# Routing weights of the last four expert units spread over rows by DMA instead of selection products

## The chip, the cores and the metric

The kernel runs on the 8 cores of one Trainium2 chip. Each core takes one of 8 sequences of 256 tokens; there is no traffic between cores. The metric is the device time of one execution in microseconds (us), on the slowest core. A comparison of two kernels uses several runs of each.

## What is computed

Two transformer blocks over x of 256 x 128 per core. The change lies in the feed-forward part of the first block, a mixture of 32 experts of width 64, of which each token uses 8, plus one shared expert that all tokens use:

```
scores   = sigmoid(h @ gate_w.T)                       # 256 x 32
combine  = scores of the chosen 8 experts of each token / their sum, else 0
for e in 32 experts:
    out += combine[:, e, None] * (silu(h @ wg[e].T) * (h @ wu[e].T)) @ wd[e].T
out += (silu(h @ shared_gate.T) * (h @ shared_up.T)) @ shared_down.T
x = x + gb * out
```

The second block (linear attention, then slots with two softmaxes) begins with a norm of this x, so it needs the whole sum.

## The kernel before, in words

Each engine runs a list of instructions that is written by hand; semaphores order the lists against each other. An engine takes its list strictly in order, so an instruction that waits holds all that is behind it on that engine.

In the expert stage everything is held transposed: 128 rows are two experts of 64 hidden features (a pair), 256 columns are the tokens. The shared expert is pair 0. UNITS groups the pairs: unit 0 is pair 0, units 1 to 8 are two pairs each, so a tile of a unit is 128 x 512. For each unit u the engines do in turn:

- TensorE, `project_unit(u)`: gate and up projections. For precision every product is three (`exact`, L293): the high part of the weights by the high part of h, the low part by the high, the high by the low. That is 12 products of 128 x 256 for a unit, into LA or LB, halves of the PSUM tile SQ.
- ScalarE, `silu(u)` (L909), writes sg. For units 0 to 3 ScalarE also copies the up half, and GpSimd multiplies (`gated`, L357); from unit EARLY = 4 on VectorE multiplies sg by the up half out of PSUM (`gated`, L556). The result is su.
- TensorE, `weights(u)` (L1229): the routing weights of a unit's four experts must stand on 64 rows each. ct2 holds the transposed table, 128 rows by 256 tokens: 32 rows of high parts, 32 of low parts, and zeros. A product of sel, a matrix of zeros and ones, by ct2 picks the high and the low row of an expert, adds them and puts the sum on its 64 rows, in the PSUM tile LC. Two products for a unit, one for each pair.
- VectorE, `weigh(u)` (L567): aw = su * LC.
- ScalarE, `unit_high(u)` (L925): aw_hi, the high part of aw.
- GpSimd, `low(u)` (L364): aw_lo = aw - aw_hi, for units 0 to 6; VectorE does it for units 7 and 8 (L648).
- TensorE, `down(u)` (L295 to L298) and `down_last(u)` (L1238, L1241, units 7 and 8): six products that add the unit to U in PSUM.

The order of TensorE's list, by unit: project(u), then weights(u - 1), then down(u - 4), with two sets of transposes for the next block between (L1294, L1302); at the end down of units 5 and 6 and `down_last` of 7 and 8. VectorE's is gated(u), weigh(u - 1). ScalarE's is silu(u), high(u - 2), except that high(6) stands ahead of silu(8). aw, aw_hi and aw_lo have three buffers, su four, sg two. When unit 8 is added, VectorE forms xt from U (L653), and the second block starts.

The table comes from VectorE's routing code: L612 writes the high part of the weights to c2, L613 the plain weight to PSUM, L616 the low part to c2; TensorE transposes c2 (L1269), and VectorE copies the result to ct2 (L635). SyncE's queue (SP) issues the loads at the start (L303 to L313), waits for the output and stores it (L316).

Of the kernel before, what the change touches and what calls it, by code (L numbers as in the profile page):

```python
# [16 lines left out]
ALU = mybir.AluOpType  # L17
# [4 lines left out]
P = 128  # L22
# [12 lines left out]
EARLY = 4  # L35
TOPK, GROUPS, TOPG = 8, 8, 4
# [29 lines left out]
def network(nc, A, out):  # L66
    with ExitStack() as ctx:
# [147 lines left out]
        sg, su, aw, comb, sl = room(raw, [(2, 2 * S), (SU, 2 * S), (AW, 2 * S), (SC, S), (SC, D)])  # L215
        disp, hid = room(raw, [(T, SLOTS), (HC, SLOTS)])
# [83 lines left out]
        with nc.Block() as block:  # L300
            @block.sync
            def _(sp):
# [17 lines left out]
            def _(pool):  # L320
# [13 lines left out]
                def later_constants():  # L334
# [3 lines left out]
                    nc.gpsimd.memset(c2[:, :, 2:4, :], 0.0).then_inc(s["sel"], 1)  # L338
# [64 lines left out]
                for u in range(1, len(UNITS) - 2):  # L403
                    low(u)
# [3 lines left out]
                pool.wait_ge(s["aw_lo_last"], 2)  # L408
# [8 lines left out]
            def _(dve):  # L417
# [140 lines left out]
                def weigh(u):  # L558

                    dve.wait_ge(s["wb"], u)  # L560
# [33 lines left out]
                def route_experts():  # L594
# [18 lines left out]
                    nc.vector.tensor_tensor(cw[:, :, :], w[:, :, :], share, ALU.mult).then_inc(s["route"], 1)  # L613
                    dve.wait_ge(s["route"], 20)
# [20 lines left out]
                nc.vector.tensor_copy(ct2[:, :], M[:, 0:S]).then_inc(s["ct"], 1)  # L635
                weigh(1)
# [4 lines left out]
                weigh(len(UNITS) - 2)  # L641
                gated(len(UNITS) - 1)
                weigh(len(UNITS) - 1)

                for u in range(len(UNITS) - 2, len(UNITS)):
# [3 lines left out]
                                            ALU.subtract).then_inc(s["aw_lo_last"], 1)  # L649

# [365 lines left out]
            def _(pe):  # L1016
# [216 lines left out]
                def down_last(u):  # L1233
# [5 lines left out]
                    pe.wait_ge(s["aw_lo_last"], u - len(UNITS) + 3)  # L1239
# [5 lines left out]
                def down(u):  # L1245
                    pe.wait_ge(s["aw_lo"], u + 1)
# [18 lines left out]
                pe.wait_ge(s["c_lo"], 1)  # L1265
                pe.wait_ge(s["ex"], 1)
# [226 lines left out]
```

## Time and profile before

| what | value |
|---|---|
| median of 3 runs | 92.94 us (92.80 to 93.41) |
| the execution that was profiled | 92.95 us |
| its span on the slowest core, first to last instruction | 91.1 us (core 3) |
| spans of the 8 cores | 89.5 to 91.1 us |
| granted clock of TensorE, core 3 | 1.000 |

A span is shorter than the time of its execution, since what lies around the program's own instructions is not in it. In the rows below a time is counted from the span's start. A timeline row is start, length, engine, line, operation, tiles, shape and count; where like instructions follow each other without a pause they share a row, whose length runs from the first one's start to the last one's end. A bracket gives the idle time ahead of the row and what ended it. PE is TensorE, DVE VectorE, ACT ScalarE, POOL GpSimd, SPq SyncE's queue. Buffer numbers are left out of names: ct is ct2, and a "moe" that is written by L556 or L567 is su or aw, which use the room of the expert weights once these are split.

### The profile page before, as it was taken

To read this page: it belongs to the slowest core of one execution; us is meant where nothing else is said; L and a number is where in the kernel's file an instruction comes from. 1 tells how busy PE (TensorE), PEld (TensorE's weight loads), DVE (VectorE), ACT (ScalarE), POOL (GpSimd) and SP (SyncE) were. 2 spreads that over 40 slices of the span, in tenths; PEclk is the share of its full clock that TensorE was granted. 3 is DMA by queue.
4 is the path that set the end of the run, shared out by engine and by line. 5 is a ranking of instruction groups with operands and counts; after the bars stand their busy time and mean duration, and the time that the engine had idled before them with its cause. 6 is when DMAs were issued, how large, how long until landed. Compare 5 with 4: busy or idle time off the path is not lost. (4 is left out here: it accounts for less than half of the span.)

```text
span 91.1 us, 1800 instructions; the slowest of 8 cores (89.5 to 91.1 us)
## 1 busy us (share of the span) xinstructions
PE 82.8 (91%) x637; PEld 71.1 (78%) x637; DVE 56.3 (62%) x167; ACT 56.3 (62%) x122; POOL 46.4 (51%) x48
## 2 busy tenths in 40 slices
PE   5799999899998999999999999999996999999920
PEld 5689687586653578999999999898895869699910
DVE  4071489999968376886486587668794667501140
ACT  4292668699989683799378975847034832992000
POOL 7537948879999933478969657430002800000000
PEclk9999999999999999999999999999999999999999
DMA  0979999993000000000000000000000000000010
GB/s 21 232 199 306 284 315 358 322 342 113 0 0 7 7 0 0 0 0 0 7 0 0 0 0 0 0 0 7 0 0 4 4 0 0 7 0 0 0 57 1
DMA packets 2171, 5.90 MB, mean 65 GB/s; under 512 B 241, under 2 KB 1010, under 8 KB 2162
## 3 DMA queue, kind: packets, MB, share of 16 engines
q1 hardware_dynamic: 2018, 5.66, 20.7%
q10 hardware_dynamic: 144, 0.13, 0.4%
q8 instruction: 5, 0.08, 0.4%
q14 instruction: 4, 0.03, 0.1%
HBM read 5.66 MB, written 0.13 MB: 64 GB/s over the span
## 5 line engine op out<-in xcount | busy, mean ns | idle before, releaser
L349 POOL TENSOR_TENSOR moe_lo<-moe,moe_hi 128x1152 fp32r<-128x1152 f32 (+1 forms) x6 | 15.0, 2497 | 2.7 <-DVE h_lo L627 2.5
L1025 PE MATMUL ps_sq<-ones 128*128 128x128 f32 x68 | 11.8, 328 | 1.0 <-DVE ones L486 1.0
L1025 PEld LDWEIGHTS ps_sq<-ones 128*128 128x128 f32 x68 | 10.6, 237 | 1.8 <-DVE ones L486 1.0
L364 POOL TENSOR_TENSOR aw_lo<-moe,aw_hi 128x512 fp32r<-128x512 f32 (+1 forms) x7 | 8.4, 1217 | 2.9 <-ACT aw_hi L925 2.9
L295 PE MATMUL ps_sq<-h_hi,moe_hi 128*128 128x256 f32 x34 | 9.9, 291 | 0.0
L431 DVE TENSOR_REDUCE nm<-ps_sq 128x4 fp32r<-128x1024 f32 x8 | 9.5, 1219 | 0.3 <-PE ps_sq L1044 0.3
L298 PE MATMUL ps_sq<-h_lo,moe_hi 128*128 128x256 f32 x34 | 9.7, 285 | 0.0
L296 PE MATMUL ps_sq<-h_hi,moe_lo 128*128 128x256 f32 x34 | 9.6, 281 | 0.0
L815 ACT ACTIVATE pt<-ps_lc 128x512 f32<-128x512 f32 x12 | 6.5, 597 | 1.6 <-PE ps_lc L1070 1.0
L925 ACT ACTIVATE aw_hi<-moe 128x512 fp32r<-128x512 f32 (+1 forms) x9 | 5.4, 607 | 2.8 <-DVE moe L567 1.8
L295 PEld LDWEIGHTS ps_sq<-h_hi,moe_hi 128*128 128x128 f32 x34 | 6.4, 189 | 0.1
L298 PEld LDWEIGHTS ps_sq<-h_lo,moe_hi 128*128 128x128 f32 x34 | 6.4, 188 | 0.0
L296 PEld LDWEIGHTS ps_sq<-h_hi,moe_lo 128*128 128x128 f32 x34 | 6.4, 189 | 0.0
L413 POOL TENSOR_TENSOR w_lo<-late,w_hi 128x512 fp32r<-128x512 f32 x1 | 1.3, 1295 | 9.9 <-ACT xn L991 9.9
L567 DVE TENSOR_TENSOR moe<-moe,ps_lc 128x512 f32<-128x512 f32 x8 | 5.3, 683 | 1.4 <-PE ps_lc L1229 1.3
L342 POOL CAST moe_hi<-moe 128x1152 fp32r<-128x1152 f32 x4 | 4.6, 1141 | 2.7 <-DMA moe<-in_moe 2.7
L909 ACT ACTIVATE moe<-ps_sq 128x512 f32<-128x512 f32 (+1 forms) x9 | 5.1, 567 | 1.0 <-POOL moe L357 1.0
L556 DVE TENSOR_TENSOR moe<-moe,ps_sq 128x512 f32<-128x512 f32 x5 | 3.4, 684 | 2.7 <-ACT moe L909 2.7
L357 POOL TENSOR_TENSOR moe<-moe 128x512 f32<-128x512 f32 (+1 forms) x4 | 4.6, 1154 | 0.6 <-ACT moe L915 0.6
L1070 PE MATMUL ps_lc<-qs,ks 25*128 25x256 f32 x24 | 3.7, 316 | 0.3 <-ACT g_mag L863 0.3
L1070 PEld LDWEIGHTS ps_lc<-qs,ks 25*128 25x128 f32 x24 | 2.4, 183 | 2.0 <-DVE qs L436 1.3
L295 PE MATMUL ps_u<-aw_hi,moe_hi 128*128 128x256 f32 x13 | 3.7, 288 | 0.0
(356 smaller groups left out, 236.6 us busy)
## 6 DMA issues: line engine op xcount, KB each, us to landing
moe<-in_moe SPq DMA_DIRECT2D x5, 576.0 KB, 12.2
late<-in_late SPq DMA_DIRECT2D x1, 768.0 KB, 13.3
mods<-in_mods SPq DMA_DIRECT2D x1, 640.0 KB, 8.5
moe<-in_moe SPq DMA_DIRECT2D x1, 384.0 KB, 15.3
mid<-in_mid SPq DMA_DIRECT2D x1, 337.5 KB, 9.4
qkv<-in_qkv SPq DMA_DIRECT2D x1, 193.5 KB, 3.4
first<-in_first SPq DMA_DIRECT2D x1, 129.0 KB, 3.5
x<-in_x ACTq DMA_DIRECT2D x1, 128.0 KB, 3.7
```

The costliest lines, as they stand in the source:

```text
L295: nc.tensor.matmul(dst, w_parts[0], x_parts[0], start=start, stop=False, skip_group_check=skip)
L296: nc.tensor.matmul(dst, w_parts[1], x_parts[0], start=False, stop=False, skip_group_check=skip)
L298: return nc.tensor.matmul(dst, w_parts[0], x_parts[1], start=False, stop=stop, skip_group_check=skip)
L349: nc.gpsimd.tensor_tensor(chunk(moe_lo, c), chunk(moe, c), chunk(moe_hi, c).bitcast(F32), ALU.subtract).then_inc(s["moe_lo_p"], 1)
L364: nc.gpsimd.tensor_tensor(aw_lo[:, u % AW, 0:n], aw[:, u % AW, 0:n], aw_hi[:, u % AW, 0:n].bitcast(F32), ALU.subtract).then_inc(s["aw_lo"], 1)
L431: nc.vector.tensor_reduce(rows.bitcast(F32R), LONG[jp].rearrange("p (j t k) -> p j t k", j=2, t=T), AX.X, ALU.max, negate=True).then_inc(s ...
L567: nc.vector.tensor_tensor(aw[:, u % AW, :], su[:, u % SU, :], LC[:, u % 2 * 512:(u % 2 + 1) * 512], ALU.mult).then_inc(s["aw"], 1)
L815: nc.scalar.activation(pt_units[u % 6][k].rearrange("p n k -> p (n k)"), st_banks[u][:, k * 512:(k + 1) * 512], ACT.Exp, scale=ATTN_SCALE) ...
L909: nc.scalar.activation(sg[:, u % 2, 0:n], LONG[u % 2][:, 0:n], ACT.Silu).then_inc(s["silu"], 1)
L925: nc.scalar.activation(aw_hi[:, u % AW, 0:n], aw[:, u % AW, 0:n], ACT.Copy).then_inc(s["aw_hi"], 1)
L1025: nc.tensor.matmul(bank[:, 0:P], ones[:, :], ones[:, :], start=True, stop=True)
L1070: last = nc.tensor.matmul(st_banks[u][:, k * 512 + t * S:k * 512 + (t + 1) * S], ks[r, g, t * P:(t + 1) * P], qs[r, g, :], start=True, sto ...
```

## The change

For units 5 to 8 (SENT = 5) the selection products go. VectorE writes the plain weight a second time, into the third block of c2 (which was zero before), so the transposed table has the 32 weights in full on rows 64 to 95. VectorE copies these 32 rows to ct, room in the SBUF tile us. When that is done (semaphore ct at 2), SP issues 16 DMAs, one for each of the 16 experts: each reads one row of ct, 1 KB in one partition, 64 times, and writes it to 64 rows of a 128 x 512 buffer. There are four such buffers, one for each unit, in room of mods (two), vaug and pt_last that is no longer used. The DMAs of a unit count on one of the semaphores moe0 to moe3, which the loads of the weights had used. `weigh(u)` of these units waits for that count and reads its weights from SBUF, not from LC.

The low parts of units 5 and 6 go from GpSimd to VectorE, so VectorE does units 5 to 8. TensorE waits for ct at 2 before it transposes the slots into M, which the copy reads. SP's new DMAs stand ahead of the two stores.

```diff
+SENT = 5
...
+        ct = us[:, 0, :]
+        sent = [flat(mods[:, 4 * n:4 * n + 4, :]) for n in range(2)] + [vaug[:, T * P:T * P + 2 * S], flat(pt_last[:, :, :])]
...
+                sp.wait_ge(s["ct"], 2)
+                for u in range(SENT, len(UNITS)):
+                    for n in range(4):
+                        e = 4 * (u - 1) + n
+                        half = slice(n % 2 * I, (n % 2 + 1) * I)
+                        sp.dma_start(sent[u - SENT][half, n // 2 * S:(n // 2 + 1) * S], ct[2 * E + e:2 * E + e + 1, :].unsqueeze(1).to_broadcast([1, I, S])
+                                     ).then_inc(s[f"moe{u - SENT}"], 16)
                 for t in range(T):
                     sp.wait_ge(s["x_new"], 5 + t)
...
-                for u in range(1, len(UNITS) - 2):
+                for u in range(1, SENT):
                     low(u)
...
-                    dve.wait_ge(s["wb"], u)
+                    if u < SENT:
+                        dve.wait_ge(s["wb"], u)
+                    else:
+                        dve.wait_ge(s[f"moe{u - SENT}"], 16 + 4 * 16)
...
+                    by = LC[:, u % 2 * 512:(u % 2 + 1) * 512] if u < SENT else sent[u - SENT]
+                    nc.vector.tensor_tensor(aw[:, u % AW, :], su[:, u % SU, :], by, ALU.mult).then_inc(s["aw"], 1)
...
+                    nc.vector.tensor_tensor(c2[:, :, 2, :], w[:, :, :], share, ALU.mult).then_inc(s["c_all"], 1)
...
+                nc.vector.tensor_copy(ct[2 * E:3 * E, :], M[2 * E:3 * E, 0:S]).then_inc(s["ct"], 1)
...
-                weigh(len(UNITS) - 2)
-                gated(len(UNITS) - 1)
-                weigh(len(UNITS) - 1)
...
+                low(SENT)
+                weigh(SENT + 2)
+                low(SENT + 1)
+                gated(SENT + 3)
+                weigh(SENT + 3)
+                low(SENT + 2)
+                low(SENT + 3)
...
-                    if u == len(UNITS) - 1:
-                        weights(u - 1)
-                        project_unit(u)
-                        weights(u)
-                    elif u > EARLY:
+                    if u > EARLY:
                         project_unit(u, halves=((0, 1) if u != EARLY + 2 else (1,)))
                         if u == EARLY + 1:
                             weights(u - 2)
-                        weights(u - 1)
-                        if u == EARLY + 1:
+                            weights(u - 1)
                             project_unit(u + 1, halves=(0,))
                     if u == EARLY:
 
+                        pe.wait_ge(s["ct"], 2)
```

VectorE's list at the end of the stage, before, from gated(6) on (L556 is gated, L567 weigh, L648 low, L653 the use of the sum; ps_lc is where the selection products put the weights):

```order
L556 TENSOR_TENSOR moe<-moe,ps_sq 128x512 [waits s_aw,s_u_ps,s_silu]
L567 TENSOR_TENSOR moe<-moe,ps_lc 128x512 [waits s_aw_lo,s_su,s_wb]
L556 TENSOR_TENSOR moe<-moe,ps_sq 128x512 [waits s_aw,s_u_ps,s_silu]
L567 TENSOR_TENSOR moe<-moe,ps_lc 128x512 [waits s_aw_lo,s_su,s_wb] x2
L556 TENSOR_TENSOR moe<-moe,ps_sq 128x512 [waits s_aw,s_u_ps,s_silu]
L567 TENSOR_TENSOR moe<-moe,ps_lc 128x512 [waits s_aw_lo,s_su,s_wb]
L648 TENSOR_TENSOR aw_lo<-moe,aw_hi 128x512 [waits s_down,s_aw_hi] x2
L653 SCALAR_TENSOR_TENSOR pt<-ps_u,gcol,pt 128x256 [waits s_x1t,s_down]
```

The same place now (L566 is gated, L583 weigh, L663 low, L676 the use of the sum):

```order
L566 TENSOR_TENSOR moe<-moe,ps_sq 128x512 [waits s_aw,s_u_ps,s_silu]
L583 TENSOR_TENSOR moe<-moe,mods 128x512 [waits s_aw_lo,s_su,s_moe0]
L566 TENSOR_TENSOR moe<-moe,ps_sq 128x512 [waits s_aw,s_u_ps,s_silu]
L583 TENSOR_TENSOR moe<-moe,mods 128x512 [waits s_aw_lo,s_su,s_moe1]
L663 TENSOR_TENSOR aw_lo<-moe,aw_hi 128x512 [waits s_down,s_aw_hi]
L583 TENSOR_TENSOR moe<-moe,vaug 128x512 [waits s_aw_lo,s_su,s_moe2]
L663 TENSOR_TENSOR aw_lo<-moe,aw_hi 128x512 [waits s_down,s_aw_hi]
L566 TENSOR_TENSOR moe<-moe,ps_sq 128x512 [waits s_aw,s_u_ps,s_silu]
L583 TENSOR_TENSOR moe<-moe,pt_last 128x512 [waits s_aw_lo_last,s_su,s_moe3]
L663 TENSOR_TENSOR aw_lo<-moe,aw_hi 128x512 [waits s_down,s_aw_hi] x2
L676 SCALAR_TENSOR_TENSOR pt<-ps_u,gcol,pt 128x256 [waits s_x1t,s_down]
```

The four weighs of units 5 to 8 wait for DMA counts (moe0 to moe3) where they waited for products (wb), and two low parts have come in ahead of gated(8).

SP's queue before, behind the loads of weights:

```order
L306 DMA moe<-in_moe 128x768
L312 DMA rows_in<-in_bqkv 1x384
L313 DMA bln_b<-in_bln 128x128
L316 DMA out<-x 128x128 [waits s_x_new] x2
L300 UNCONDITIONAL_BRANCH [waits s_stored]
```

The same place now:

```order
L309 DMA moe<-in_moe 128x768
L315 DMA rows_in<-in_bqkv 1x384
L316 DMA bln_b<-in_bln 128x128
L322 DMA mods<-us 64x1x256 [waits s_ct]
L322 DMA mods<-us 64x1x256 x7
L322 DMA vaug<-us 64x1x256 x4
L322 DMA pt_last<-us 64x1x256 x4
L326 DMA out<-x 128x128 [waits s_x_new] x2
L303 UNCONDITIONAL_BRANCH [waits s_stored]
```

Sixteen DMAs of 64 x 256 stand between the last load and the stores; only the first waits.

## Rows read from the trace of the kernel before

**Rows 1.** The page: its first line, and the chain that ended last by engine.

```profile
span 91.1 us, 1800 instructions; the slowest of 8 cores (89.5 to 91.1 us)
...
PE 19%; DVE 8%; issue 1%; ACT 1%; DVEq 0%
```

**Rows 2.** Windows, core 3: length, busy of PE, PEld, DVE, ACT, POOL, PEclk, DMA.

```profile
49.40:54.85 5.45, 5.45 (x49) 5.45 (x48) 3.17 (x5) 4.86 (x10) 3.60 (x4) 1.00 0.00 0
54.85:58.40 3.55, 3.55 (x33) 3.55 (x31) 2.76 (x4) 2.62 (x4) 1.81 (x3) 1.00 0.00 0
```

**Rows 3.** Timeline of TensorE in the expert stage.

```profile
45.06 0.60 PE L1294 MATMUL ps_m<-ident,slot_n 128*128 128x128 f32 x4
...
49.52 0.40 PE L1229 MATMUL ps_lc<-ct,sel 128*128 128x256 f32 x2
...
49.75 0.28 PE L295 MATMUL ps_u<-aw_hi,moe_hi 128*128 128x256 f32 x1
...
58.28 0.40 PE L1241 MATMUL ps_u<-aw_lo,moe_hi 128*128 128x256 f32 x2
```

**Rows 4.** Timeline of VectorE in the expert stage.

```profile
42.07 0.22 DVE L613 TENSOR_TENSOR ps_m<-w,ps_m 128x64 f32<-128x64 f32 x1
...
43.71 0.42 DVE L635 CAST ct<-ps_m 128x256 fp32r<-128x256 f32 x1 [1.09 <-PE ps_m L1269]
45.02 1.29 DVE L567 TENSOR_TENSOR moe<-moe,ps_lc 128x512 f32<-128x512 f32 x2 [0.89 <-PE ps_lc L1229]
...
50.99 0.68 DVE L567 TENSOR_TENSOR moe<-moe,ps_lc 128x512 f32<-128x512 f32 x1
52.66 0.69 DVE L556 TENSOR_TENSOR moe<-moe,ps_sq 128x512 f32<-128x512 f32 x1 [0.99 <-ACT moe L909]
53.27 1.28 DVE L567 TENSOR_TENSOR moe<-moe,ps_lc 128x512 f32<-128x512 f32 x2
55.13 0.69 DVE L556 TENSOR_TENSOR moe<-moe,ps_sq 128x512 f32<-128x512 f32 x1 [0.59 <-ACT moe L909]
55.91 0.69 DVE L567 TENSOR_TENSOR moe<-moe,ps_lc 128x512 f32<-128x512 f32 x1
56.60 1.41 DVE L648 TENSOR_TENSOR aw_lo<-moe,aw_hi 128x512 fp32r<-128x512 f32 x2
58.72 0.48 DVE L653 SCALAR_TENSOR_TENSOR pt<-ps_u,gcol,pt 128x256 f32<-128x256 f32 x1 [0.71 <-PE ps_u L1241]
```

**Rows 5.** Timeline of ScalarE at the end of the expert stage.

```profile
53.98 0.63 ACT L925 ACTIVATE aw_hi<-moe 128x512 fp32r<-128x512 f32 x1 [0.56 <-DVE moe L567]
54.52 0.58 ACT L909 ACTIVATE moe<-ps_sq 128x512 f32<-128x512 f32 x1
55.94 1.34 ACT L925 ACTIVATE aw_hi<-moe 128x512 fp32r<-128x512 f32 x2 [0.84 <-PE ps_u L298]
```

**Rows 6.** Timeline of GpSimd, the low part of unit 4.

```profile
50.95 1.29 POOL L364 TENSOR_TENSOR aw_lo<-moe,aw_hi 128x512 fp32r<-128x512 f32 x1 [0.69 <-ACT aw_hi L925]
```

**Rows 7.** Timeline of SyncE's queue: the last two loads and the stores.

```profile
7.68 0.43 SPq L312 DMA_DIRECT2D rows_in<-in_bqkv  x1
8.15 0.35 SPq L313 DMA_DIRECT2D bln_b<-in_bln  x1
87.18 0.82 SPq L316 DMA_DIRECT2D out<-x  x2
```

**Rows 8.** DMA issues of the whole span: KB each, median us from issue to landing.

```profile
out<-x SPq DMA_DIRECT2D x2, 64.0 KB, 1.6
```

**Rows 9.** Windows, core 3, half a microsecond of the loads; columns as in rows 2.

```profile
20.00:20.50 0.50, 0.50 (x5) 0.33 (x6) 0.50 (x1) 0.50 (x1) 0.50 (x1) 1.00 1.06 415
```

**Rows 10.** DMA view of core 0, 22.5 to 23.5 us: GB/s in 40 slices, packets, queue.

```profile
GB/s 0 20 41 20 0 0 20 41 21 20 20 21 20 20 21 20 20 20 21 20 41 21 20 0 20 0 20 20 20 21 21 20 20 41 21 21 20 20 20 20
DMA packets 50, 0.02 MB, mean 20 GB/s; under 512 B 11, under 2 KB 50, under 8 KB 50
...
q1 hardware_dynamic: 50, 0.02, 7.6%
```

More of the change, by code:

```diff
@@ L337, in later_constants @@
                     nc.gpsimd.memset(proc[:, :, D:D + 1], 1.0).then_inc(s["sel"], 1)
-                    nc.gpsimd.memset(c2[:, :, 2:4, :], 0.0).then_inc(s["sel"], 1)
+                    nc.gpsimd.memset(c2[:, :, 3:4, :], 0.0).then_inc(s["sel"], 1)
                 def expert_high(c):
@@ L407, in _ @@
                 pool.wait_ge(s["se_hi"], 2)
-                pool.wait_ge(s["aw_lo_last"], 2)
+                pool.wait_ge(s["aw_lo_last"], len(UNITS) - SENT)
                 nc.gpsimd.tensor_tensor(se_lo[:, :], se_t[:, :], se_hi[:, :].bitcast(F32), ALU.subtract).then_inc(s["se_lo"], 1)
@@ L564, in weigh @@
                         dve.wait_ge(s["su"], u - EARLY + 1)
-                    if u >= AW:
+                    if u >= SENT + AW:
+                        dve.wait_ge(s["aw_lo_last"], u - SENT - AW + 1)
+                    elif u >= AW:
                         dve.wait_ge(s["aw_lo"], u - AW + 1)
-                    nc.vector.tensor_tensor(aw[:, u % AW, :], su[:, u % SU, :], LC[:, u % 2 * 512:(u % 2 + 1) * 512],
-                                            ALU.mult).then_inc(s["aw"], 1)
+                    by = LC[:, u % 2 * 512:(u % 2 + 1) * 512] if u < SENT else sent[u - SENT]
+                    nc.vector.tensor_tensor(aw[:, u % AW, :], su[:, u % SU, :], by, ALU.mult).then_inc(s["aw"], 1)
                 def route_groups():
@@ L640, in _, with low @@
                     weigh(u - 1)
-                weigh(len(UNITS) - 2)
-                gated(len(UNITS) - 1)
-                weigh(len(UNITS) - 1)
-                for u in range(len(UNITS) - 2, len(UNITS)):
+                def low(u):
                     dve.wait_ge(s["aw_hi"], u + 1)
@@ L1238, in down_last @@
                             nc.tensor.matmul(U[:, 0:S], part[:, p, 2, :], aw_hi[:, u % AW, k * S:(k + 1) * S], start=False, stop=False)
-                    pe.wait_ge(s["aw_lo_last"], u - len(UNITS) + 3)
+                    pe.wait_ge(s["aw_lo_last"], u - SENT + 1)
                     for k, p in enumerate(UNITS[u]):
@@ L1245, in down @@
                 def down(u):
-                    pe.wait_ge(s["aw_lo"], u + 1)
+                    pe.wait_ge(s["aw_lo" if u < SENT else "aw_lo_last"], u + 1 if u < SENT else u - SENT + 1)
                     for k, p in enumerate(UNITS[u]):
@@ L1265, in _ @@
                 pe.wait_ge(s["c_lo"], 1)
+                pe.wait_ge(s["c_all"], 1)
                 pe.wait_ge(s["ex"], 1)
```

## Prediction

> **What bounds the kernel now.** I read the page first: the slowest core spans 91.1 us, and its chain that ended last is a mixture with TensorE ahead [rows 1]. The execution that was profiled took 92.95 us, so 1.85 us lie around the span; the median of the runs shown is 92.94 us, the same. I make the sum against 92.95.
>
> Then the windows of the expert stage, where the change lies. In both windows TensorE is busy for the whole stretch, and its clock is granted at 1.00, which is the 2.4 GHz level [rows 2]. The timeline says the same more finely: the two selection products of unit 5 begin at 49.52 and the next product at 49.75, so a product is issued every 0.115 us and nothing lies between [rows 3]. The last product of the stage begins inside the row at 58.28 and VectorE takes its sum at 58.72. So at first sight each product that goes is 0.115 us won.
>
> But the lists of VectorE and ScalarE show a second chain that ends almost with TensorE's. At the end of the stage each step starts when the one before it ends: unit 8's silu 54.52 (ScalarE, after unit 6's high part at 53.98), gated 55.13, weigh 55.91, high part (inside the ScalarE row at 55.94, which ends at 57.28), low part 57.31 to 58.01 (the second half of the row at 56.60), then the low products from 58.28 [rows 3 to 5]. Its slack against TensorE is under 0.3 us. Whatever delays weigh(8) by more moves the end of the stage, and nothing behind the stage can start without that sum.
>
> **The change part by part.** *Removed.* Four units times two selection products: 8 x 0.115 = 0.92 us of TensorE. Their waits on VectorE's weigh go too; they cost nothing now, as TensorE never stood still.
>
> *Added ahead of the transfers.* One more product of the routing table on VectorE (nearest row 42.07, 0.22 us) and one more copy of 32 rows by 256 out of PSUM (nearest row 43.71, 0.42 us). The first falls before the transposes of the table; VectorE idles 1.09 us for them before 43.71, and they stand behind other products on TensorE, which never pauses, so I cost it at nothing, at most 0.22. The copy lies in VectorE's idle time of 0.89 us before 45.02; its bounds are nothing and 0.42, I take nothing. TensorE's new wait for it stands ahead of the transposes of the slots (45.06); the copy is done by 43.71 + 0.42 + 0.42 = 44.55, so it does not bite [rows 3, 4].
>
> *Moved to VectorE.* The low parts of units 5 and 6, 2 x 0.69 us (half of the row at 56.60 each) [rows 4]. They stand in its list between weigh(6) and gated(8). Operations with no wait follow each other every 0.61 us there (52.66 to 53.27). If every weight were there in time, VectorE would run gated(7) 52.66, weigh(6) 53.27, low(5) 53.88, weigh(7) 54.49, low(6) 55.10, gated(8) 55.71 instead of 55.13, then, with the 0.78 us of before between these two, weigh(8) 56.49, the high part to 57.86, the low part from 57.89 to 58.58. TensorE would then start the last low products at 58.64, not 58.28: 0.36 us later, in spite of 0.92 us of products gone. That is the price of this part alone. When the weights are late (below), VectorE waits anyway, and low(5), low(6) and low(7) lie in these waits or beside high(8): I then take nothing.
>
> *The transfers.* 16 DMAs, each reading one row of 1 KB in SBUF 64 times: 64 KB each, 1,048,576 bytes in all. They go on SP's queue, where nothing waits but the two stores at the end, whose results are later in any case. What is queued behind the new waits is what counts: weigh(5) stands ahead of gated(7) on VectorE, that ahead of weigh(6), that ahead of ScalarE's high(6), and this ahead of silu(8). So the units wait one after the other, and weigh(8) cannot begin before the last of the 16 has landed.
>
> No row of before shows 64 readings of one SBUF row, so I bound it. From below: SP issues a DMA every 0.47 us (7.68 to 8.15) and a 64 KB store out of SBUF lands 1.6 us after its issue [rows 7, 8]. First issue at 44.6; the last at 44.6 + 15 x 0.47 = 51.65, landed at 53.3, ahead of every need. From above: all 16 engines together moved 415 GB/s at their best, which is 25.9 GB/s for one engine's path [rows 9]. If the one place in SBUF that holds the row answers 16 engines no faster than one path carries, 1,048,576 B / 25.9 GB/s = 40.5 us. There is a row for such a pattern, though its source is HBM: the last load is one row of 512 B spread over 128 rows, and on core 0, when it is alone, it crawls at 20 GB/s while the 16 engines are 7.6% busy [rows 7, 10]. The engines were not what held it; the common source was. At 20 GB/s the transfers would take 52.4 us. On core 3 the same load was quicker, so this row isn't proof, but it is the nearest to the pattern, and the change does the same thing 16 times. I take the 25.9 GB/s end: the source is SBUF, reached by the same paths.
>
> The Trainium skill, "SBUF — State Buffer", section "Door 1: The DMA port swizzle", says that DMA reaches SBUF through 16 ports of about 27.2 GB/s and that the partition number decides the port. Partitions 80 to 83, the four rows of unit 5, lie on one port by its table, and so for each later unit. No run here shows a port; by that figure, an estimate, the transfers take 38.6 us and the sum below would be 121.7.
>
> *Sum.* The fixed part of a transfer is 1.6 us less the 0.16 us that 64 KB take at 415 GB/s, so 1.44. The last lands at 44.6 + 1.44 + 40.5 = 86.5. Weigh(8) begins there and not at 55.91, 30.6 us later. From weigh(8) to VectorE's taking of the sum are 2.81 us (55.91 to 58.72) [rows 4], before as after, for low(7) fits beside high(8). So 92.95 + 30.6 = 123.6 us. The products saved are worth nothing then: TensorE waits.
>
> One cost I leave at zero: TensorE will stand still some 9 us at a time between units, and every stretch of before has its clock at 1.00, so no row prices what follows such idling. If all of TensorE's part of the last chain, 19% of 91.1 us, ran at half the clock, 17 us would be added [rows 1]; the upper end allows for some of it.
>
> **The rivals.**
> *The source is no limit (not slower).* If 64 readings of a row move at 102 GB/s or more, a DMA takes no more than 0.64 us, and the last lands by 44.6 + 1.44 + 16 x 0.64 = 56.3, in time for weigh(8) at 56.49. For it: 16 engines read, each only 4 KB of a DMA, and the load of bln_b was not slow on every core. Against it: the 20 GB/s of rows 10. Then VectorE's list decides, by the 0.36 us above: 93.3 us, no change. Its own bounds are 92.5 and 94.1. The Trainium skill (same page, section "Who interferes with whom") says that a VectorE instruction with two SBUF inputs waits for a GpSimd instruction that reads SBUF. The weigh of unit 5 has its weights in SBUF now and would meet low(4), which runs from 50.95 to 52.24 [rows 6]; before, at 50.99, one input was PSUM and it ran beside it; no row of before has the two kinds at once. By that rule gated(7) starts near 52.85 instead of 52.66 and this case is 93.5.
>
> *TensorE stays the bound.* If VectorE's operations from SBUF are quicker than those rows, or the waits fall better, the 0.92 us come through: 92.0 us. Against it: the chain of rows 4 and 5 has under 0.3 us to give and gets two more operations.
>
> *The four units' rows are served side by side.* Each unit's 256 KB need 10.1 us at one path's rate; if the engines run ahead in the queue so that all four groups are read at once, all have landed at 44.6 + 1.44 + 10.1 = 56.1. Weigh(5) then starts at 56.1, not at 50.99, and the rest follows as in the first rival, 5.1 + 0.36 us later: 98.4 us. For it: the four groups of rows are different places. Against it: each engine takes its pieces in the order of the queue, four DMAs of one unit first. A place twice as quick as a path (20.2 us in all, weigh(8) at 66.2) gives about 103.
>
> **How the numbers follow.** The forecast (one place, one path's rate) has 0.52; its own range is 115 to 131 us, from some overlap of neighbouring units to 22 GB/s or a slower TensorE behind the stage. Side by side or a place twice as quick: 0.12. No limit at the source: 0.30. TensorE bound and the gain whole: 0.06. A measurement tells about 1% from no change here, 0.93 us. Faster than that: most of the last case, 0.05. Within it: nearly all of the third and the rest of the last, 0.30. Slower: 0.65, the first two and the third's upper end. The range for 8 in 10 has to reach from the no-limit case to the upper end of the forecast: 92.8 to 131.
>
> **What would show it.** Right: SP's 16 issues from about 44.6; a DMA share of a few per cent to a tenth at 20 to 27 GB/s of what is read, for some 40 us; VectorE idle before weigh(5) to weigh(8), released by DMA, about 10 us each; TensorE idle between. Wrong: the 16 landings follow the issues by about 2 us each, and VectorE's gaps before the weighs end on ScalarE or not at all; then gated(8) near 55.7 and the stage's last sum near 59.1 confirm the first rival, and 57.8 the second. If TensorE's products behind the stage take longer than before, the term that I left at zero was one.

## The result, and the profile after

The changed kernel takes 116.97 us (median of 4 runs, 116.49 to 117.42) beside 92.87 us (92.57 to 93.41) of the kernel before in the same session: a ratio of 1.259, interval 1.254 to 1.264. The forecast was 123.6 us. The execution that was profiled took 116.49 us, 1.9 us more than its span.

The page of the kernel after, its first line, two rows of 40 slices and the chain by engine, answers to [rows 1]:

```profile
span 114.6 us, 1804 instructions; the slowest of 8 cores (113.3 to 114.6 us)
...
PE   6999999998999999996000503505999979999940
...
PEclk9999999999999999999965555555699999999886
...
PE 15%; DVE 6%; issue 1%; ACT 1%; DVEq 0%
```

TensorE, which was never idle in the expert stage, now is for most of slices 20 to 28 (counted from 1, 2.9 us each), and its granted clock falls there. The windows of the stage on core 6, which answer to [rows 2]:

```profile
49.40:54.85 5.45, 4.02 (x34) 3.82 (x33) 0.55 (x2) 1.73 (x4) 1.72 (x2) 1.00 0.80 40
54.85:63.00 8.15, 0.00 (x0) 0.00 (x0) 1.71 (x4) 0.94 (x3) 0.00 (x0) 0.72 0.72 35
63.00:72.00 9.00, 2.99 (x12) 2.70 (x13) 2.42 (x4) 1.70 (x3) 0.00 (x0) 0.50 0.82 33
72.00:81.00 9.00, 3.37 (x16) 3.08 (x16) 2.08 (x4) 2.12 (x3) 1.27 (x1) 0.50 0.35 14
```

In the second window TensorE does nothing at all; in the third and fourth it works a third of the time, at a clock of 0.50, the 1.2 GHz level. In the first three windows DMA has a share of 0.72 to 0.82 while it moves only 33 to 40 GB/s.

SyncE's queue, and the DMA view from 42 to 86 us (GB/s in 40 slices of 1.1 us; the queue's packets, MB, share of 16 engines):

```profile
43.15 12.46 SPq L322 DMA_DIRECT2D mods<-us  x8
...
62.16 8.49 SPq L322 DMA_DIRECT2D pt_last<-us  x4
```

```profile
GB/s 0 0 29 28 26 27 27 27 27 29 90 27 25 29 24 31 43 56 41 27 29 27 28 27 74 29 21 25 28 21 27 21 0 0 0 0 0 0 0 0
...
q1 hardware_dynamic: 1280, 1.05, 56.3%
```

The first DMA is issued at 43.15, the last ends its issue at 70.65; an issue that takes 0.6 us when the queue is free stands for up to 2.6 us here, while the DMAs ahead of it are still being served. The rate is about 27 GB/s (21 to 31) in all slices but three bumps (90; 41 to 56; 74), which fall where one unit's DMAs end and the next unit's begin. The 1024 pieces of 1 KB kept the engines for 0.563 x 16 x 44 us in all, 0.39 us a piece.

VectorE before the first weigh, and at the end of the stage; this answers to [rows 4]:

```profile
40.59 0.22 DVE L628 TENSOR_TENSOR ps_m<-w,ps_m 128x64 f32<-128x64 f32 x1
...
42.24 0.43 DVE L651 CAST ct<-ps_m 128x256 fp32r<-128x256 f32 x1 [1.09 <-PE ps_m L1293]
...
43.55 1.29 DVE L583 TENSOR_TENSOR moe<-moe,ps_lc 128x512 f32<-128x512 f32 x2 [0.44 <-PE ps_lc L1252]
```

```profile
54.50 0.69 DVE L583 TENSOR_TENSOR moe<-moe,mods 128x512 f32<-128x512 f32 x1 [4.90 <-DMA mods<-us]
...
62.23 0.69 DVE L583 TENSOR_TENSOR moe<-moe,mods 128x512 f32<-128x512 f32 x1 [6.44 <-DMA mods<-us]
...
69.31 0.69 DVE L583 TENSOR_TENSOR moe<-moe,vaug 128x512 f32<-128x512 f32 x1 [5.78 <-DMA vaug<-us]
...
77.44 0.69 DVE L583 TENSOR_TENSOR moe<-moe,pt_last 128x512 f32<-128x512 f32 x1 [6.24 <-DMA pt_last<-us]
...
80.90 0.48 DVE L676 SCALAR_TENSOR_TENSOR pt<-ps_u,gcol,pt 128x256 f32<-128x256 f32 x1 [1.38 <-PE ps_u L1264]
```

The third routing product costs nothing: from L628 (L613 before) to the copy of the table are 1.65 us, before 1.64. The second copy lies in the idle time ahead of weigh(1), which is 0.44 instead of 0.89 us. Then the four weighs of units 5 to 8 (L583) begin at 54.50, 62.23, 69.31 and 77.44, each 0.02 us or so behind its unit's last landing, after idle time that DMA ends.

TensorE, the first product after each wait and two that follow each other, answers to [rows 3]:

```profile
63.58 0.58 PE L298 MATMUL ps_u<-aw_hi,moe_hi 128*128 128x256 f32 x1 [10.16 <-DVE aw_lo L663]
...
70.66 0.58 PE L298 MATMUL ps_u<-aw_hi,moe_hi 128*128 128x256 f32 x1 [5.43 <-DVE aw_lo L663]
...
78.79 0.80 PE L1264 MATMUL ps_u<-aw_lo,moe_hi 128*128 128x256 f32 x2 [5.63 <-DVE aw_lo L663]
79.38 0.41 PE L1261 MATMUL ps_u<-aw_hi,moe_hi 128*128 128x256 f32 x1
79.60 0.41 PE L1261 MATMUL ps_u<-aw_hi,moe_lo 128*128 128x256 f32 x1
```

Products follow each other every 0.21 us (79.38, 79.60), not every 0.12.

Told from the copy of the table on, which the cores reach at different times, the two profiled executions compare like this:

| part | before, core 3 | after, core 6 | difference |
|---|---|---|---|
| start to the copy of the table | 43.71 | 42.24 | -1.47 |
| copy to weigh(8) | 12.20 | 35.20 | +23.00 |
| weigh(8) to VectorE's use of the sum | 2.81 | 3.46 | +0.65 |
| from there to the end of the span | 32.4 | 33.7 | +1.3 |
| span | 91.1 | 114.6 | +23.5 |

Nearly all is the wait for the last DMA. The 1.3 us of the fourth row hold a second fall of the clock, to 0.81 from 106 to 113 us, which only cores 6 and 7 show. What is left to explain is why the transfers take 34.3 us from first issue to last landing, and where 2 us behind weigh(8) come from.

### The profile page after: what moved, and what is told of

Its sections match the earlier page's. It is cut to its first block and busy times, and to the rows that moved or that the text cites. A ratio compares the mean times of both kernels' runs of the same rounds, so it can differ in the third digit from the quotient of the medians.

```text
span 114.6 us, 1804 instructions; the slowest of 8 cores (113.3 to 114.6 us)
## 1 busy us (share of the span) xinstructions
PE 85.2 (74%) x629; PEld 73.3 (64%) x629; DVE 58.5 (51%) x171; ACT 56.4 (49%) x122; POOL 43.8 (38%) x46
## 5 line engine op out<-in xcount | busy, mean ns | idle before, releaser
L298 PE MATMUL ps_u<-aw_hi,moe_hi 128*128 128x256 f32 x13 | 4.6, 354 | 15.6 <-DVE aw_lo L663 15.6
L298 PEld LDWEIGHTS ps_u<-aw_hi,moe_hi 128*128 128x128 f32 x13 | 2.9, 225 | 16.1 <-DVE aw_lo L663 16.1
L419 POOL TENSOR_TENSOR se_lo<-se_t,se_hi 128x512 fp32r<-128x512 f32 x1 | 1.3, 1272 | 28.5 <-DVE aw_lo L663 28.5
L583 DVE TENSOR_TENSOR moe<-moe,mods 128x512 f32<-128x512 f32 x2 | 1.4, 692 | 11.3 <-DMA mods<-us 11.3
L374 POOL TENSOR_TENSOR aw_lo<-moe,aw_hi 128x512 fp32r<-128x512 f32 (+1 forms) x5 | 5.8, 1194 | 1.8 <-ACT aw_hi L948 1.8
L1264 PE MATMUL ps_u<-aw_lo,moe_hi 128*128 128x256 f32 x4 | 1.4, 457 | 5.6 <-DVE aw_lo L663 5.6
L1264 PEld LDWEIGHTS ps_u<-aw_lo,moe_hi 128*128 128x128 f32 x4 | 1.0, 320 | 5.9 <-DVE aw_lo L663 5.9
```

What stands on the lines that cost most here:

```text
L298: nc.tensor.matmul(dst, w_parts[0], x_parts[0], start=start, stop=False, skip_group_check=skip)
L374: nc.gpsimd.tensor_tensor(aw_lo[:, u % AW, 0:n], aw[:, u % AW, 0:n], aw_hi[:, u % AW, 0:n].bitcast(F32), ALU.subtract).then_inc(s["aw_lo"], 1)
```

## The experiments

Times are compared with the kernel before in the same session, whose median was between 92.87 and 93.55 us, so ratios are given. "Copy to weigh(8)" is the second part of the table above; it frees a comparison from the cores' different starts.

**Which rows are read.** Three theories were put against each other: S, rows that lie side by side are answered through one place at some 27 GB/s; R, one row that is read 64 times is slow in itself; Q, SBUF to SBUF is slow on this queue whatever it reads.

*e1, the four rows of a unit eight rows apart.* The third block of the table is written in another order, so the same weights stand on rows 64 + 8b + a for expert 4a + b:

```diff
-nc.vector.tensor_tensor(c2[:, :, 2, :], w[:, :, :], share, ALU.mult)
+nc.vector.tensor_tensor(c2[:, :, 2, :].rearrange("p t (b a) -> p t a b", b=4), w[:, :, :].rearrange("p t (a b) -> p t a b", b=4),
+                        inv.unsqueeze(2).unsqueeze(3).to_broadcast([P, T, E // 4, 4]), ALU.mult)
...
-ct[2 * E + e:2 * E + e + 1, :]
+ct[2 * E + e % 4 * 8 + e // 4:2 * E + e % 4 * 8 + e // 4 + 1, :]
```

> The same 16 DMAs in the same order, but the four rows of a unit lie 8 partitions apart (64 + 8b + a instead of 64 + 4a + b). Theory S (a group of rows that lie side by side in SBUF is answered through one place at about 27 GB/s, whoever asks): the four DMAs of a unit are served side by side, all 16 land within 10 to 12 us of the first issue, no weigh waits for long, and VectorE's list decides: 93.3 us (92.8 to 94). Rival R (one row read 64 times is slow in itself, 2.4 us, and the queue takes one row after the other): nothing changes, 117 us. Rival Q (a transfer from SBUF to SBUF on this queue takes 2.4 us whatever it reads): 117 us.

Measured: 100.43 us, ratio 1.077 (1.074 to 1.081). Only the places of the 16 rows changed, and by the ratios 17 of the 24 us are gone. But S had said 93.3; the weighs still wait. VectorE and the DMA view of 42 to 66 us (slices of 0.6 us):

```profile
51.59 1.39 DVE L583 TENSOR_TENSOR moe<-moe,mods 128x512 f32<-128x512 f32 x1 [0.33 <-DMA mods<-us]
...
61.38 0.69 DVE L583 TENSOR_TENSOR moe<-moe,pt_last 128x512 f32<-128x512 f32 x1 [1.15 <-DMA pt_last<-us]
```

```profile
GB/s 0 0 0 0 0 0 43 34 29 53 94 56 39 94 101 77 51 72 113 84 62 84 96 77 55 82 99 84 60 70 55 15 0 0 0 0 0 0 0 0
```

The rate is 50 to 110 GB/s. The last landing, 61.36, is 16.6 us behind the first issue at 44.79; less the 1.44 us that the prediction reckons as the fixed part of a transfer, 15.1 us for 1 MiB, 69 GB/s. The lost time is not all waiting: TensorE's clock is at 0.50 from 58 to 68 us on this core.

*e2, each DMA reads 64 different rows of ct2 (so the weights of units 5 to 8 are others).*

```diff
-ct[2 * E + e:2 * E + e + 1, :].unsqueeze(1).to_broadcast([1, I, S])
+ct2[half, :].bitcast(F32)
```

> Each DMA reads 64 different rows of ct2 instead of one row 64 times, so the weights of units 5 to 8 are not the routing weights; bytes, targets, count and order of the DMAs stay. S and R: every DMA lands about 2 us after its issue, SP issues every 0.5 to 0.6 us, and the time is that of VectorE's list, 93.3 us (92.8 to 94). Q: 117 us.

Measured: 95.04 us, ratio 1.019 (1.014 to 1.023). Q falls: same queue, same bytes, same destinations, and the engines hold a piece of 1 KB for 0.185 x 16 x 24 / 1024 = 0.07 us instead of 0.39:

```profile
q1 hardware_dynamic: 1280, 1.05, 18.5%
```

```profile
43.68 4.98 SPq L322 DMA_DIRECT2D mods<-ct  x8
```

SP issues them every 0.63 us (8 from 43.68 to 48.71), slower than the 0.47 us of the loads [rows 7], so 16 issues take 10 us at this pace. One of them takes longer, on this core 1.91 us from 49.98 on, while 16 KB of code are loaded (DMA view from 49.9 to 52 us):

```profile
q8 instruction: 1, 0.02, 4.4%
```

On each of the 8 cores one issue is held like this, and it ends 0.37 to 0.39 us after such a load does. That the load is what holds it is read from these times and was not tried by itself. Unit 8 is 0.66 us late here. VectorE's weigh(5) and weigh(8), and GpSimd's low(4):

```profile
50.06 1.80 DVE L583 TENSOR_TENSOR moe<-moe,mods 128x512 f32<-128x512 f32 x1
...
56.58 0.69 DVE L583 TENSOR_TENSOR moe<-moe,pt_last 128x512 f32<-128x512 f32 x1 [0.66 <-DMA pt_last<-ct]
```

```profile
50.02 1.29 POOL L374 TENSOR_TENSOR aw_lo<-moe,aw_hi 128x512 fp32r<-128x512 f32 x1 [0.68 <-ACT aw_hi L948]
```

Here weigh(5) reads its weights from SBUF beside low(4) and takes 1.80 us; e4 below has the same pair with the weights in PSUM. On cores 3 and 5, where the held issue takes 0.97 and 1.13 us, VectorE does not stand idle ahead of weigh(8); core 3:

```profile
56.59 0.69 DVE L583 TENSOR_TENSOR moe<-moe,pt_last 128x512 f32<-128x512 f32 x1
```

From the copy to weigh(8) are 12.78 and 12.83 us there, beside 12.69 in e4 with no DMAs, and 13.81 us on core 6. So SP's pace by itself is just in time; late is what follows the held issue.

*e3, the order of the DMAs turned: the first rows of units 5, 6, 7 and 8, then the second ones, and so on.*

```diff
-for u in range(SENT, len(UNITS)):
-    for n in range(4):
+for n in range(4):
+    for u in range(SENT, len(UNITS)):
```

> Only the order of the 16 DMAs changes: the first row of each of the four units, then the second of each, and so on; the rows stay where they are. S: four DMAs that follow each other read from four different places, so all have landed about 12 us after the first issue; but unit 5's last DMA is now the 13th, so weigh(5) starts near 55 and the time is about 98 us (96 to 101). R and Q: the DMAs still take 33 us together and unit 5 is complete only after some 26 of them: 117 us or more, up to 122.

Measured: 101.35 us, ratio 1.086 (1.079 to 1.092). R falls: every DMA still reads one row 64 times, the very same rows, and only which four stand next to each other in the queue has changed. Four rows side by side, read one after another, get 27 GB/s together; four rows four apart get some 70. The DMA view of core 4, 42 to 66 us:

```profile
GB/s 0 0 0 0 0 48 29 36 85 116 75 56 85 89 91 60 73 51 87 99 79 56 75 99 70 60 53 130 51 22 0 0 0 0 0 0 0 0 0 0
```

From the first issue at 44.02 to the last landing are 16.34 us, less 1.44, 14.9 us for 1 MiB.

*e7, eight groups of four rows in turn.* The table is written so that the DMA for expert e reads row 64 + 4 (e mod 8) + e div 8.

```diff
-ct[2 * E + e:2 * E + e + 1, :]
+ct[2 * E + e % 8 * 4 + e // 8:2 * E + e % 8 * 4 + e // 8 + 1, :]
```

> The changed kernel with the 32 weights written in another order, so that DMA number i reads a row of group i mod 8 of the eight groups of four rows (row 64 + 4 (e mod 8) + e div 8); same DMAs, same bytes, no place read by two of eight DMAs that follow each other. Theory S8 (only readings of one group stand in each other's way): SP's pace decides, 16 x 0.64 us, the last lands near 57.5: 95.5 (94.5 to 97). Theory K (each DMA reads its row at 27 GB/s at most, and the 16 engines, each in order, hold only two to three DMAs at work, as in the kernel with four groups, where 64 KB took 0.94 us): 100.4 again (99.5 to 101).

Measured: 100.65 us, ratio 1.077 (1.072 to 1.083), the same as with four groups. More places give nothing more, as K had it. That K's reason is the true one (the engines, each in its own order, are at two to three DMAs at a time) was not tried by itself.

**What the DMAs cost apart from the rate.** *e6, only units 7 and 8 are sent, from the rows of the change.*

```diff
-for u in range(SENT, len(UNITS)):
+for u in range(SENT + 2, len(UNITS)):
...
-by = LC[:, u % 2 * 512:(u % 2 + 1) * 512] if u < SENT else sent[u - SENT]
+by = LC[:, u % 2 * 512:(u % 2 + 1) * 512] if u < SENT + 2 else sent[u - SENT]
```

> The changed kernel with 8 of the 16 DMAs: only units 7 and 8 are sent, from the same rows; units 5 and 6 multiply what the selection products of units 3 and 4 left in PSUM, so their weights are wrong and their DMAs left out. Theory S (one place at 27 GB/s, and only what lands after its need costs): unit 7 lands where unit 5 did, at 54.5, when it is needed; unit 8 lands at 62.2 instead of 56.48, 5.7 late on the 93.8 of the kernel with no DMAs: 99.5, and up to 0.7 for TensorE's clock: 99.0 to 100.5. Rival P (each DMA has its price, 24.1 / 16 = 1.5 us): 8 of them cost 12 us: 105.

Measured: 102.65 us, ratio 1.098 (1.090 to 1.105), between the two and outside the range of S, nearer to it (1.098 x 92.9 = 102.0 us, 2.5 more than 99.5). Core 5 of e6, unit 7 and unit 8:

```profile
55.77 0.69 DVE L583 TENSOR_TENSOR moe<-moe,vaug 128x512 f32<-128x512 f32 x1 [1.27 <-DMA vaug<-us]
...
63.51 0.69 DVE L583 TENSOR_TENSOR moe<-moe,pt_last 128x512 f32<-128x512 f32 x1 [5.84 <-DMA pt_last<-us]
```

Unit 7 waits 1.27 us. Unit 8 is late as S has it: 18.94 us behind the first issue at 44.57, and unit 6 in the changed kernel came 19.08 us behind the first issue there (62.23 and 43.15). S had taken its 62.2 from a core that issues at 43.15; this core issues 1.4 us later, and TensorE's clock costs more than the 0.7 allowed (weigh(8) to the sum is 3.46 us, and 34.2 us lie behind it). So what counts is not 1.5 us a DMA but the distance of the last landing from its need.

*e4, no DMAs at all, and no selection products for units 5 to 8, which take what is left in LC.*

```diff
-sp.dma_start(sent[u - SENT][half, n // 2 * S:(n // 2 + 1) * S], ...)
...
-by = LC[:, u % 2 * 512:(u % 2 + 1) * 512] if u < SENT else sent[u - SENT]
+by = LC[:, u % 2 * 512:(u % 2 + 1) * 512]
```

> The 16 DMAs are left out, and so are the selection products of units 5 to 8 as in the changed kernel; weigh of these units reads what the products of units 3 and 4 left in PSUM, so units 5 to 8 get wrong weights. It shows the rest of the change by itself. If VectorE's list decides (two more low parts ahead of gated(8)): 93.2 us, 0.36 slower than before. If TensorE decides: 92.0 us, 0.92 faster.

Measured: 93.8 us, ratio 1.007 (1.004 to 1.010). Eight products fewer and still no faster, and by the ratio 0.3 us slower than VectorE's list alone makes it; e8 below takes that up. VectorE and GpSimd on core 0, whose copy of the table is at 43.79:

```profile
51.08 0.68 DVE L574 TENSOR_TENSOR moe<-moe,ps_lc 128x512 f32<-128x512 f32 x1
...
55.16 0.68 DVE L654 TENSOR_TENSOR aw_lo<-moe,aw_hi 128x512 fp32r<-128x512 f32 x1
55.76 0.68 DVE L559 TENSOR_TENSOR moe<-moe,ps_sq 128x512 f32<-128x512 f32 x1
56.48 0.69 DVE L574 TENSOR_TENSOR moe<-moe,ps_lc 128x512 f32<-128x512 f32 x1
...
59.15 0.49 DVE L667 SCALAR_TENSOR_TENSOR pt<-ps_u,gcol,pt 128x256 f32<-128x256 f32 x1 [0.60 <-PE ps_u L1255]
```

```profile
51.04 1.29 POOL L367 TENSOR_TENSOR aw_lo<-moe,aw_hi 128x512 fp32r<-128x512 f32 x1 [0.68 <-ACT aw_hi L939]
```

This is the list of the prediction, row by row: low(6) forecast for 55.10, found at 55.16; gated(8) 55.71 and 55.76; weigh(8) 56.49 and 56.48 (the copy stands at 43.79 here, at 43.71 there). And weigh(5), at 51.08 beside low(4) at 51.04, takes 0.68 us with its weights in PSUM, 1.80 in e2 with both inputs in SBUF.

*e9, e4 with the low parts of units 5 and 6 back on GpSimd and VectorE's list as before.*

```diff
-for u in range(1, SENT):
+for u in range(1, 7):
     low(u)
```

> The kernel with no DMAs and no selection products for units 5 to 8 (stale weights), with the low parts of units 5 and 6 back on GpSimd and VectorE's list as before. Theory L (the two low parts on VectorE are the price of this part): weigh(8) starts 12.2 us after the copy of the table, not 12.65, and GpSimd's program has its old length: 93.8 - 0.49 - 0.36 = 92.95 (ratio 0.997 to 1.002). Rival T (TensorE is the bound, 0.92 us of products come through): 92.0 (0.990).

Measured: 93.25 us, ratio 0.999 (0.996 to 1.003). Copy to weigh(8) is 12.14 us (core 0) beside 12.69 in e4: the two low parts were that. The sum is taken 14.82 us behind the copy, before 15.01, so by the rows 0.2 us of the products come through; the ratio does not resolve that.

*e8, e4 with GpSimd's program at its old length, by four waits that are long fulfilled.* It came from the table's row "from there to the end of the span": behind the sum e4 takes 32.6 to 32.8 us on the cores whose clock is 1.00 throughout (before: 32.4), and up to the last result the two agree within 0.01 us. The DMA view of e4's last 4.6 us on core 4 shows why:

```profile
q1 hardware_dynamic: 288, 0.13, 9.8%
q14 instruction: 1, 0.01, 0.7%
```

```diff
+for _ in range(4):
+    pool.wait_ge(s["moe_lo_p"], 5)
 pool.wait_ge(s["rows"], 32)
```

> The kernel with no DMAs and no selection products for units 5 to 8 (stale weights), with four waits that are long fulfilled put into GpSimd's list ahead of L409, so that its program is as long as before the change. Theory F: in every changed kernel 0.36 us stand at the very end because GpSimd's program is four instructions shorter and its last fetch of code then falls between the two barriers of the end instead of into a wait at 69 us; with the four back the stretch behind the sum is 32.4 us again, not 32.75, and the time 93.8 - 0.36 = 93.45 (ratio 1.0035). Rival: the 0.36 have to do with the change itself: 93.8 again (1.0073).

Measured: 93.67 us, ratio 1.004 (1.001 to 1.007), 32.3 to 32.5 us behind the sum, and no transfer of instructions there. The interval overlaps that of e4; the rows carry the reading. Before, this transfer (8 KB on the queue that loads code) fell between 69 and 71 us of the span, in e8 it falls at 73 to 74, where GpSimd has time.

**TensorE's clock.** *e5 and e5b, products of ones while TensorE waits.* In e5 they were twice as many in time as meant (each of the products is two passes), so they themselves held up the down parts: 129.82 us, ratio 1.387 (1.379 to 1.395), and nothing follows but that the clock stays at 1.00 on three cores and 32.6 to 32.7 us lie behind the sum there.

> The changed kernel with products of ones by ones on TensorE (80 ahead of unit 5's down part, 42 ahead of unit 6's, 42 between unit 7's high and low products) where it waited for weights; nothing else. Theory C: of the 24.1 us, some 2.0 are TensorE's clock, granted at 0.50 in the stretch 60 to 70 after idling: weigh(8) to the taking of the sum took 3.46 us where the core before took 2.79, and what lies behind the sum 33.7 where it took 32.4. With TensorE busy both go back: 115.0 (114.7 to 115.5). Theory N: the longer stretches have another cause (the later transfers, code), and the products change nothing: 117.0 (116.5 to 117.5).

With half of them, inside the waits:

```diff
 for u in range(len(UNITS) - EARLY, len(UNITS) - 2):
+    keep_busy(LC[:, 512:1024], 38 if u == SENT else 21)
     down(u)
...
+if u == SENT + 2:
+    keep_busy(LC[:, 512:1024], 21)
 pe.wait_ge(s["aw_lo_last"], u - SENT + 1)
```

> The changed kernel with products of ones by ones on TensorE while it waits (38 ahead of unit 5's down part, 21 ahead of unit 6's, 21 between unit 7's high and low products, each two passes of 0.113 us: 8.6, 4.7 and 4.7 us, inside waits of 10.2, 5.4 and 5.6). Theory C: with the clock at its upper level weigh(8) to the sum goes from 3.46 back to 2.67 us, and what lies behind the sum from 33.5 to 32.75: 117.0 - 0.79 - 0.75 = 115.4 (115.0 to 115.8), 1.24 of the kernel before. Theory N: the longer stretches have another cause: 117.0 (116.5 to 117.5), 1.26.

Measured: 116.86 us, ratio 1.251 (1.247 to 1.256), by the ratios 0.7 us less than 1.259. The two intervals overlap, and the ratio lies between the two theories, so the rows have to tell them apart. Windows and VectorE on its slowest core:

```profile
55.00:63.00 8.00, 8.00 (x74) 8.00 (x74) 1.29 (x2) 0.90 (x2) 0.00 (x0) 1.00 0.74 39
65.00:70.00 5.00, 4.90 (x43) 4.90 (x44) 0.04 (x1) 0.59 (x2) 0.00 (x0) 1.00 0.79 29
...
82.00:95.00 13.00, 11.91 (x86) 11.18 (x86) 8.57 (x41) 4.88 (x18) 2.14 (x3) 0.88 0.00 1
```

```profile
79.09 0.69 DVE L583 TENSOR_TENSOR moe<-moe,pt_last 128x512 f32<-128x512 f32 x1 [6.30 <-DMA pt_last<-us]
...
81.77 0.48 DVE L676 SCALAR_TENSOR_TENSOR pt<-ps_u,gcol,pt 128x256 f32<-128x256 f32 x1 [0.60 <-PE ps_u L1266]
```

The half that lies before the sum came: clock 1.00, weigh(8) to the sum 2.68 us. The other half came on five of eight cores (32.8 us behind the sum); on three the clock falls once more at the sum (on this one to 0.50 until 85 us, 0.88 on average from 82 to 95), and 33.3 to 33.8 us lie behind it, though TensorE had been at work before. Such a fall is not tied to the DMAs: core 1 of e4, which has none, is at 0.50 from 65 to 68 us and takes 33.4 us behind the sum. Why it comes stays open.

**What the products are worth.** *e10, e9 with ScalarE's two operations on w1, which stand ahead of silu(7), moved behind the last high part.*

```diff
-                    if u == EARLY + 2:
-                        nc.scalar.activation(w1, w1, ACT.Copy, scale=at(mid, "gx", 1))
...
                 for u in range(len(UNITS) - 2, len(UNITS)):
                     unit_high(u)
+                nc.scalar.activation(w1, w1, ACT.Copy, scale=at(mid, "gx", 1))
```

> As the kernel with the low parts back on GpSimd (no DMAs, stale weights), and ScalarE's two operations on w1 (1.24 us, ahead of silu(7)) moved behind the last high part. Theory O: ScalarE's and VectorE's chain was what held the end once the products are gone; 0.6 us earlier it is about level with TensorE, and 0.5 to 0.9 of the 0.92 us come through: 92.2 (91.9 to 92.5; ratio 0.990 to 0.995). Rival: silu(8) still waits for high(6), nothing comes through: 92.95 (1.000).

Measured: 92.53 us, ratio 0.993 (0.990 to 0.995). Core 3 (copy at 43.22):

```profile
54.86 0.69 DVE L575 TENSOR_TENSOR moe<-moe,ps_lc 128x512 f32<-128x512 f32 x1
...
57.54 0.48 DVE L666 SCALAR_TENSOR_TENSOR pt<-ps_u,gcol,pt 128x256 f32<-128x256 f32 x1 [0.60 <-PE ps_u L1253]
```

The sum is taken 14.32 us behind the copy, before 15.01 (58.72 - 43.71): 0.69 of 0.92 us come through once the other chain is shortened. The move of the two operations was not run by itself in the kernel before.

*e11, a version meant to gain: units 7 and 8 by DMA with spaced rows, products for 5 and 6, and the rest as the expectation says.*

```diff
-SENT = 5
+SENT = 7
...
+down(5)
+down_high(6)
+down_high(7)
+down_low(6)
+down_low(7)
+down_high(8)
+down_low(8)
```

> A version meant to gain: only units 7 and 8 by DMA (8 DMAs), the four rows of a unit eight rows apart, selection products for units 5 and 6 as before; ScalarE's two operations on w1 behind the last high part; low part of unit 5 on GpSimd, of 6 to 8 on VectorE behind weigh(8), and TensorE takes the high products of units 6 and 7 ahead of the low ones; two long fulfilled waits keep GpSimd's program at its old length. Theory: by the kernel with spaced rows a first unit lands 6.8 us and a second 9.9 us behind the first issue, at 50.9 and 54.0 on a core that issues at 44.1; weigh(7) is needed at 52.9 and weigh(8) at 54.9, so both are in time; weigh(7) meets GpSimd's low(5) and waits 0.5 us, inside the wait for silu(8). Four selection products go, 4 x 0.118 = 0.47 us, and TensorE is the bound again: 92.4 beside 92.9 before (ratio 0.993 to 0.997). Rival: a wait for the DMAs or the two SBUF inputs beside GpSimd sets the end instead: 93.2 or more (1.003 and up).

Measured: 93.23 us, ratio 1.001 (0.997 to 1.005): the time of before. It lies between the two theories, and its interval reaches into the second one's range. Core 3, VectorE and GpSimd's low(5):

```profile
52.41 1.07 DVE L586 TENSOR_TENSOR moe<-moe,mods 128x512 f32<-128x512 f32 x1
...
54.45 0.69 DVE L586 TENSOR_TENSOR moe<-moe,mods 128x512 f32<-128x512 f32 x1
55.06 1.89 DVE L667 TENSOR_TENSOR aw_lo<-moe,aw_hi 128x512 fp32r<-128x512 f32 x3
57.65 0.48 DVE L678 SCALAR_TENSOR_TENSOR pt<-ps_u,gcol,pt 128x256 f32<-128x256 f32 x1 [0.70 <-PE ps_u L1267]
```

```profile
51.63 1.30 POOL L375 TENSOR_TENSOR aw_lo<-moe,aw_hi 128x512 fp32r<-128x512 f32 x1 [0.55 <-ACT aw_hi L950]
```

No weigh waits for a DMA. But weigh(7) takes 1.07 us beside low(5), and VectorE has three low parts behind weigh(8); the sum is taken 15.12 us behind the copy (42.53). By these rows the saving of four products was given back by VectorE's list, which has the low part of unit 6 more; that was not tried by itself. So no version here with all the weights in place beats the kernel before.

## Why the prediction was right, and where a size was off

The direction and the mechanism came as forecast. The range for 8 in 10, 92.8 to 131 us, took in no change as well as 41% more, so a time inside it says little; the forecast's own range was 115 to 131 us, and 116.97 lies near its lower end. The steps one by one:

- *One place answers the 16 engines.* Shown by e1, e2 and e3: with the rows elsewhere the same DMAs cost 1.077, with 64 different rows 1.019, beside 1.259. The Trainium skill, "SBUF — State Buffer", section "Door 1: The DMA port swizzle", puts four neighbouring rows on one port of about 27.2 GB/s; the trace agrees with about 27 GB/s (21 to 31) where one unit is read, and with bumps where the queue passes to the next four rows. By that figure four ports would give 109 GB/s, an estimate. Measured are 69 with four groups and with eight, so e1's expectation missed, and beyond four groups something else than their number sets the rate; what it is stays open.
- *The rate of 25.9 GB/s:* close to the 27 measured, but in part by luck. It is a sixteenth of what all engines moved at their best, and no row of before ties the rate of one place in SBUF to that share.
- *Transfers of 40.5 us: the term that was mis-sized.* From first issue to last landing are 34.3 us; less 1.44, 32.8 us. At 27 GB/s instead of 25.9 it would be 38.8; the other 6 us are the overlap at the three changes of unit, which the text had allowed for in the range and not in the sum. The weighs come 7.1 to 8.1 us apart, and VectorE idles 4.9 to 6.4 us before each, not 10.
- *First issue 0.89 us behind the copy:* 0.91. *weigh(8) begins with the last landing:* so it does.
- *Third product, second copy, selection products: nothing each:* so they are, in the rows above.
- *low(5), low(6) and low(7) beside waits:* right in the changed kernel; and the price of 0.36 us that was worked out for the case without waits is 12.69 - 12.20 - (2.81 - 2.67) = 0.35 in e4.
- *The clock's term, left at zero:* some 1.6 us, 0.65 ahead of the sum and about 1 behind it on core 6, part of it by the fall at 106 us. Of these e5b took back the first and, on five cores, the second. TensorE's waits were 10.2, 5.4 and 5.6 us, not 9 each.
- *0.36 us at the very end* stood in no step: a code transfer that fell into no wait any more (e8).
- *A DMA share of a few per cent to a tenth:* wrong. It is 0.72 to 0.82. A piece that waits for its source keeps its engine, unlike in [rows 10], so these rows weren't the same pattern.
- *SP's pace of 0.47 us:* 0.6 for these DMAs. In the forecast it doesn't matter; in the first rival it does: at 0.6 us the last landing comes just at its need, and the one issue that is held while code is loaded makes it late on six of eight cores (e2).

So 12.20 + 23.00 us to weigh(8) against a forecast of 42.83 (0.89 + 41.94) are 7.6 us less, the zero terms 2.0 more and the earlier copy 1.5 less, which is the 7.1 us between 123.6 and 116.49.

The rivals: "no limit at the source" needed the last landing by 56.3, 12.6 us behind the copy; e2, which has no such limit, lands unit 8 13.8 us behind it on core 6, and is 1.019. On cores 3 and 5, without that wait, weigh(8) begins only 0.1 us later than with no DMAs. The list that this rival works with holds within 0.1 us (e4). "TensorE stays the bound" is refuted by e4 and e9, and comes true to three quarters when ScalarE's list is changed as well (e10). "Side by side" (98.4) is not how the change runs, but nearly how e3 does (101.35). The Trainium skill (same page, "Who interferes with whom") lets a VectorE instruction with two SBUF inputs wait for GpSimd's reading; e2 agrees: weigh(5) takes 1.12 us longer. The rival's estimate of 0.2 was for the start of gated(7) behind it, and of this 0.04 came (9.01 us behind the copy in e2, 8.97 in e4).

The ladder, each step by its ratio to before: nothing but the products gone 0.999 (e9); VectorE's two low parts and the code's place +0.008 (e4); 16 DMAs at SP's pace, with one issue held, +0.011 (e2); four groups of rows in place of 64 rows +0.059 (e1); all four rows of a unit side by side +0.182. The last two steps hold what TensorE's clock costs after the waits.

## What to carry over

A value that is spread by reading one SBUF row many times runs at the rate of the place that holds the row, here 27 GB/s for all 16 engines, not at theirs; rows that are read one after another belong in different groups, and even then 1 MiB took 15 us. Before work is taken from the engine that bounds a stage, look at how far the next chain is behind it: here it was under 0.3 us, so of 0.92 us of products 0.2 came through by the rows, and nothing that the times could show, until that chain was shortened too. And what counts of a transfer is its last landing less the need, not its bytes: by the ratios over e4, half of the DMAs cost 8.4 us (e6) and all of them 23.4.

## What the runs showed of the hardware that was not expected

- A queue of DMAs that read one place holds SP too: an issue takes 0.6 us free and up to 2.6 us here (8 issues in 12.46 us).
- One issue is held while 16 KB of code are loaded: 0.97 to 1.91 us instead of 0.6 on the 8 cores of e2.
- Four groups of rows give 69 GB/s, eight give the same (first issue to last landing 16.6 us in e1 and e7).
- Two SBUF inputs on VectorE beside a GpSimd operation: 1.80 us (e2), 1.39 us (e1) or 1.07 us (e11) instead of 0.68. The excess is what was left of GpSimd's operation (1.25, 0.83 and 0.52 us), less 0.12 to 0.13 us.
- Four instructions fewer on GpSimd cost 0.36 us at the end of the program, by where its next 8 KB of code are loaded.
- TensorE's granted clock, 1.00 all through on core 3 before, fell to 0.50 at 58 us, while TensorE stood idle (53.4 to 63.6 us), and stayed there to 82 us, though TensorE worked in between. In e5b it dropped at the sum on three cores even where TensorE had been kept at work (0.88 in 82 to 95 us), and on one or two cores each of e4, e9 and e10 at 63 to 65 us with no DMAs at all.
